# Maxima seven steps ahead, side work regrouped over the steps, and ring waits counted per bank in a fused cross-attention block

## What was changed

Maxima are made seven steps ahead instead of six; their transpose comes at the end of the second step of a group and not within the third, and its result is sent in the third step and not in the fourth. The other units move: both halves of an input transpose in one step, statistics and normalisation spread differently, layer-norm outputs in steps 9 and 10, output projection in steps 11 and 12. In the batches that stand outside the loop (the first four and last four of the program) a unit waits for the last unit that really used its bank, and not for the one that the full pattern would have there. At the start the weights are split after the first tokens and the small vectors are loaded on another queue; TensorE waits for one constant fewer. The transposes and the layer norm of the first feed-forward turn are issued within the last batch, and the output projection of the last batch goes from turn 1 to turn 3, its inversion and scaling from turn 0 to turns 1 and 2.

```diff
--- before.py
+++ after.py
...
-    LEAD = KC + 2
...
+    IN_AT = {1: "k", 3: "q"}
+    V_AT = {2: 0, 4: 1, 5: 2, 6: 3}
+    OUT_AT = {9: "k", 10: "q"}
+    WO_AT = {11: 0, 12: 1}
+    P_AT = {13: ("k", 0), 14: ("k", 1), 15: ("q", 0)}
...
@@ -82,22 +98,21 @@
     for s in range(STEPS):
...
-        m_places += [(("m", s, k), q_off) for k in range(2)]
-        if s % KC == 2:
-            m_places.append((("mt", s), int(s + 2 >= STEPS)))
-        m_places += [(("m", s, k), q_off) for k in (2, 3)]
+        m_places += [(("m", s, k), q_off) for k in range(HG)]
+        if s % KC == 1:
+            m_places.append((("mt", s), int(s + 3 >= STEPS)))
         if s == 0:
...
-        if 1 <= s <= 4:
-            e_places.append((("v", s - 1), 1))
-        if 4 <= s <= 7:
-            e_places.append((("in", "kkqq"[s - 4], s % 2), 2))
-        if s in (9, 12):
-            e_places += [(("out", "kq"[s // 12], t), 2) for t in range(CT)]
-        if s in (10, 11):
-            m_places.append((("wo", s - 10), -1))
-        if s >= 13:
-            e_places.append((("p", "kkq"[s - 13], (s - 13) % 2), 2))
+        if s in IN_AT:
+            e_places += [(("in", IN_AT[s], half), 2) for half in range(2)]
+        if s in V_AT:
+            e_places.append((("v", V_AT[s]), 1))
+        if s in OUT_AT:
+            e_places += [(("out", OUT_AT[s], t), 2) for t in range(CT)]
+        if s in WO_AT:
+            m_places.append((("wo", WO_AT[s]), -1))
+        if s in P_AT:
+            e_places.append((("p",) + P_AT[s], 2))
...
     def free(self, b, name):
-        return self.through(b, self.at[name] - self.size)
+
+        i = self.at[name] - self.size
+        if whole(b):
+            while self.place(b, i)[0] >= B_FIRST and not self.used(*self.place(b, i)):
+                i -= self.size
+        return self.through(b, i)
+
+    def place(self, b, i):
+        return b + i // len(self.places), i % len(self.places)
...
                 def batch(b, par):
+                    if whole(b) and b == -1:
+                        for g in range(NG - 1):
+                            fill_stack(0, g, 0)
                     if on(b):
                         fill_stack(b, NG - 1, par)
                     if on(b - 1):
                         store_pv(b - 1, NG - 1)
                         load_ctx(b - 1)
-                        store_inverse(b - 1)
-                    if on(b + 1):
-                        fill_stack(b + 1, 0, 1 - par)
-                    if on(b):
-                        store_pv(b, 0)
-                    if on(b - 1):
-                        spread_inverse(b - 1)
                     if on(b + 3):
                         load(b + 3, "k")
                         load(b + 3, "q")
-                    if on(b + 1):
+                    if on(b - 1):
+                        store_inverse(b - 1)
+                    if on(b + 1) and not zero(b + 1):
+                        fill_stack(b + 1, 0, 1 - par)
+                    if on(b - 1):
+                        spread_inverse(b - 1)
+                    if on(b):
+                        store_pv(b, 0)
+                    if on(b + 1) and not zero(b + 1):
                         fill_stack(b + 1, 1, 1 - par)
                     if on(b):
                         store_pv(b, 1)
-                    if on(b + 1):
+                    if on(b + 1) and not zero(b + 1):
                         fill_stack(b + 1, 2, 1 - par)
...
                 batches(sp, batch)
+                store_pv(B - 1, NG - 1)
                 load_r(2, 0)
-                store_pv(B - 1, NG - 1)
                 load_ctx(B - 1)
+                load_r(3, 1)
                 store_inverse(B - 1)
                 spread_inverse(B - 1)
+                store(0)
+                load_r(4, 0)
+                store(1)
+                load_r(5, 1)
+                store(2)
+                sp.wait_ge(r_stored, (B - 1) * DMA)
                 store_r(B - 1)
-                load_r(3, 1)
-                store(0)
-                with sp.Fori(1, B // 2 - 1) as i:
+                sp.wait_ge(r_stored, B * DMA)
+                with sp.Fori(2, B // 2 - 1) as i:
...
@@ -502,15 +530,16 @@
                         inv_std(b + 2, "k")
                         if not early(b + 2):
                             normalise(b + 2, "k")
+                        inv_std(b + 2, "q")
                     if on(b - 1):
                         scale_ctx(b - 1)
                         split_ctx(b - 1)
-                    if on(b + 2):
-                        inv_std(b + 2, "q")
-                        if not zero(b + 2):
-                            for name in "kq":
-                                for t in range(CT):
-                                    split_ln(b + 2, name, par, t)
+                    if on(b + 2) and not zero(b + 2):
+                        for name in "kq":
+                            for t in range(CT):
+                                split_ln(b + 2, name, par, t)
+                    if zero(b + 2):
+                        pool.wait_ge(ln_lo_done["q"], CT)
...
+                def split_weights():
+                    act.wait_ge(weights, 4 * DMA)
...
-                        if s % KC == 3:
+                        if on(b):
+                            exp(b, s, 1)
+                        if s % KC == 2:
                             place_max(b, s - 1)
                         if on(b):
-                            exp(b, s, 1)
                             exp(b, s, 2)
...
+                        if s in IN_AT and on(b + 2):
+                            take_tok(b, IN_AT[s], 0)
+                            take_tok(b, IN_AT[s], 1)
+                        if s == 4 and zero(b + 2):
+                            split_weights()
+                            act.wait_ge(vectors, 7 * DMA)
+                        if s in V_AT and on(b + 1):
+                            take_v(b, V_AT[s], 1 - par)
+                        if s in OUT_AT and on(b + 2):
+                            for t in range(CT):
+                                take_ln(b, OUT_AT[s], par, t)
+                        if s in P_AT and on(b + 2):
+                            take_proj(b, *P_AT[s])
+                        if is_last(b) and s == 12:
                             take_tok_f(0, 0)
                             take_tok_f(0, 1)
+                        if is_last(b) and s == 15:
+                            take_ln_f(0)
...
-                for dst, v in ((gq, ln_q_g), (bq, ln_q_b), (gk, ln_kv_g), (bk, ln_kv_b),
-                               (gf, ffn_g), (bf, ffn_b), (b2_col, b2)):
-                    act.dma_start(dst, v.rearrange("(t p) -> p t", p=P),
-                                  allow_slow_non_contiguous=True).then_inc(weights, DMA)
-                act.wait_ge(weights, 11 * DMA)
...
+                act.wait_ge(consts, 2)
+                act.activation(rstd["q"][:, :], neg_half[:, :], ACT.Copy)
...
-                take_ln_f(0)
                 turns(act, turn)
...
-                def normalise(n, name):
+                def normalise(n, name, c):
                     dve.wait_ge(rstd_step[name], n * 2 + 2)
-                    for c in range(KC):
-                        dve.tensor_scalar(tok[name][:, c, :], tok[name][:, c, :], mv[name][:, c, 0:1],
-                                          rstd[name][:, c:c + 1], ALU.subtract, ALU.mult
-                                          ).then_inc(normed[name], 1)
+                    dve.tensor_scalar(tok[name][:, c, :], tok[name][:, c, :], mv[name][:, c, 0:1],
+                                      rstd[name][:, c:c + 1], ALU.subtract, ALU.mult
+                                      ).then_inc(normed[name], 1)
...
@@ -821,46 +865,42 @@
                     prep, first = on(b + 2), zero(b + 2)
                     for s in range(STEPS):
                         row_max(b, s, 0)
+                        if prep and s in (2, 4):
+                            token_stats(b + 2, "kq"[s // 4], 0)
+                        if prep and s in (7, 8):
+                            normalise(b + 2, "q", 2 * s - 14)
                         row_max(b, s, 1)
-                        if s % KC == 2:
-                            split_max(b, s)
+                        if prep and s in (7, 8):
+                            normalise(b + 2, "q", 2 * s - 13)
                         if s in (0, 1) and zero(b + 1):
                             split_proj("q", s)
-                        if prep and s in (5, 7):
-                            token_stats(b + 2, "kq"[s // 7], 0)
-                        if prep and s in (6, 8):
-                            token_stats(b + 2, "kq"[s // 8], 1)
-                        if prep and s == 11:
-                            normalise(b + 2, "q")
                         row_max(b, s, 2)
+                        if prep and s in (2, 4):
+                            token_stats(b + 2, "kq"[s // 4], 1)
```

(142 more changed lines are left out.)

25 lines of the change are left out of this document (10 added, 15 removed).

## The program it belongs to

```python
# x, ctx: (16, 256, 512) float32; C = 256, H = 16 heads of DH = 16
q  = layer_norm(transpose(x   + pos_enc), ln_q_g,  ln_q_b)     # (16, 512, 256)
kv = layer_norm(transpose(ctx + pos_enc), ln_kv_g, ln_kv_b)
Q, K, V = split(q @ Wq), split(kv @ Wk), split(kv @ Wv)
attn = einsum('bhqd,bhkd->bhqk', Q, K) / sqrt(DH)
y    = merge(einsum('bhqk,bhkd->bhqd', softmax(attn), V)) @ Wo
r    = y + q
h    = layer_norm(r, ffn_ln_g, ffn_ln_b)
out  = transpose(gelu(h @ W1 + b1, exact) @ W2 + b2 + r)
```

## Where the time went without the edit

| | before |
|---|---|
| median of 3 runs (lowest, highest) | 1305.18 us (1302.08, 1315.98) |
| the profiled execution, its time | 1314.33 us |
| its span | 1312.5 us |
| busy TensorE matmuls / weight loads | 1196.2 us (91%) / 630.8 us (48%) |
| busy VectorE / ScalarE / GpSimd | 945.9 us (72%) / 853.8 us (65%) / 559.4 us (43%) |
| granted TensorE clock, mean | 0.965 |

### Its profile

One profiled execution on the slowest core, in us unless ns is written; L12 is line 12 of the kernel. 1 busy time (PEld: TensorE's weight loads), 2 busy tenths in 40 slices (PEclk: granted clock), 3 DMA queues, 4 the chain that ended last, 5 costly groups with the idle time before them and its releaser, 6 DMA issues. The chain is left out here.

```text
span 1312.5 us, 24885 instructions
## 1 busy us (share of the span) xinstructions
PE 1196.2 (91%) x6656; PEld 630.8 (48%) x6656; DVE 945.9 (72%) x1876; ACT 853.8 (65%) x1578; POOL 559.4 (43%) x546
## 2 busy tenths in 40 slices
PE   2789989999999989999999999989997986999998
PEld 1544444444444434444444444444443334788887
DVE  5369787777788777878787878787877635566664
ACT  2237767676767666767676767767675565576764
POOL 5063454546373736373746455454621123122221
PEclk9999999899999899999989999999999587999999
DMA  3254464545354453545453544464446201222221
GB/s 112 48 98 99 100 150 104 140 103 142 96 134 118 111 130 100 144 109 133 104 131 98 131 112 120 113 141 113 119 102 177 62 33 59 97 77 83 91 69 65
DMA packets 69974, 140.04 MB, mean 107 GB/s; under 512 B 16625, under 2 KB 20209, under 8 KB 67825
## 3 DMA queue, kind: packets, MB, share of 16 engines
q1 hardware_dynamic: 64576, 136.88, 39.9%
q10 hardware_dynamic: 5296, 2.11, 0.6%
HBM read 45.10 MB, written 34.08 MB: 60 GB/s over the span
## 5 line engine op out<-in xcount | busy, mean ns | idle before, releaser
L772 DVE TENSOR_REDUCE neg_max<-m_ps 128x1 f32<-128x512 f32 x1024 | 652.9, 682 | 186.5 <-PE m_ps L1004 164.3
L576 ACT ACTIVATE probs<-e_ps 128x512 f32<-128x512 f32 x1024 | 563.6, 604 | 261.9 <-PE e_ps L1015 224.9
L1004 PE MATMUL m_ps<-stacks 48*128 48x512 f32 x1024 | 405.2, 472 | 18.8 <-DVE neg_max L772 17.4
L1015 PE MATMUL e_ps<-stacks 50*128 50x512 f32 x1024 | 390.2, 461 | 28.6 <-DMA stacks<-m_parts 23.2
L1015 PEld LDWEIGHTS e_ps<-stacks 50*128 50x128 f32 x1024 | 163.9, 192 | 278.9 <-ACT probs L576 160.8
L1024 PE MATMUL pv_ps<-probs,v_ones 128*32 128x512 f32 x2048 | 286.6, 633 | 5.0 <-ACT probs L576 4.5
L1004 PEld LDWEIGHTS m_ps<-stacks 48*128 48x128 f32 x1024 | 167.0, 192 | 51.5 <-DVE neg_max L772 48.7
L443 POOL TENSOR_SCALAR rstd_k<-mv_k 128x4 f32<-128x4 f32 x16 | 3.7, 230 | 304.7 <-DVE mv_k L735 304.7
L652 ACT ACTIVATE stacks<-e_ps,b_col 128x512 fp32r<-128x512 f32 x64 | 44.3, 692 | 62.3 <-PE e_ps L1092 62.0
L1024 PEld LDWEIGHTS pv_ps<-probs,v_ones 128*32 128x32 f32 x2048 | 41.1, 110 | 87.8 <-issue 43.7
L475 POOL TENSOR_TENSOR parts<-full_kq,parts 128x512 fp32r<-128x512 f32 x60 | 77.1, 1285 | 9.1 <-POOL parts L473 0.5
(11 more groups left out here) (110 smaller groups left out, 1589.8 us busy)
## 6 DMA issues: line engine op xcount, KB each, us to landing
stacks<-parts SPq DMA_DIRECT2D x384, 128.0 KB, 3.8
ctx_scratch<-pv_sb SPq DMA_DIRECT2D x64, 256.0 KB, 3.4
kv_in<-in_ctx_dram SPq DMA_DIRECT2D x16, 512.0 KB, 6.5
x_in<-in_x_dram SPq DMA_DIRECT2D x16, 512.0 KB, 4.0
q_res<-ln_q SPq DMA_DIRECT2D x16, 512.0 KB, 4.6
ctx_raw<-ctx_scratch SPq DMA_DIRECT2D x32, 256.0 KB
inv_sum<-inv_scratch SPq DMA_DIRECT2D x32, 256.0 KB
r_scratch<-r_out SPq DMA_DIRECT2D x16, 512.0 KB, 4.0
```

Source lines behind the costliest of these rows:

```text
L576: act.activation(probs[:, s % 2, j, :], e_ps[ER.bank(("e", s, k))][:, :], ACT.Exp, scale=SCALE).then_inc(e_taken, 1)
L772: dve.tensor_reduce(neg_max[:, g % 2, col:col + 1], m_ps[MR.bank(unit)][:, :], AX_X, ALU.max, negate=True).then_inc(m_taken, 1)
L1004: pe.matmul(m_ps[MR.bank(unit)][:, :], q_rows[:, c * P:(c + 1) * P], k_rows, start=True, stop=True).then_inc(m_made, 1)
L1015: pe.matmul(e_ps[ER.bank(unit)][:, :], k_rows[:, c * P:(c + 1) * P], q_rows, start=True, stop=True).then_inc(e_made, 1)
```

## A guess before measuring

TensorE was taken to bound the kernel, with its waits and slower clock to win back, not work. Terms made 46 us, less 5 us for new waits: 1305 - 41 = 1264 us, range 1240 to 1292.

## Timing with the edit

Change in run time: -5.2%.

| | before | changed |
|---|---|---|
| median of 4 runs (lowest, highest), us | 1310.58 (1302.08, 1327.1) | 1238.16 (1233.34, 1249.07) |
| profiled execution, span, us | 1312.5 | 1247.3 |
| first exponential of batch 0 at, us | 91.5 | 70.7 |
| from there to the first exponential of batch 15, us | 926.6 | 897.4 |
| from there to the end of the last exponential, us | 62.5 | 53.4 |

The ratio of the changed kernel to the kernel before is 0.9479, with a 95% interval of 0.9376 to 0.9583: faster, by 5.2%. It is taken from the means of the runs without the 1327.1 us one of the kernel before, which showed the slower state of the chip, and so it is not the ratio of the medians. The two profiles differ by 65.2 us: 20.8 in the start, 29.2 in batches 0 to 14, 9.1 in batch 15, 6.1 in the feed-forward.

What follows compares the result with a forecast made beforehand.

Steps and rivals of the forecast that it cites:

- The placed maxima: TensorE's 23.2 us of waits for maxima placed by DMA: sending them about 2 us earlier was to win back 16 us.
- The maximum banks: Waits of maximum scores for a freed bank, 17.4 us in 40: no VectorE normalisation burst, paired statistics and transposes, 5 us.
- The output projection: Its 12.0 us wait for the scaled context: a step later, GpSimd sooner, last one two turns later, 9 us won.
- The start: Before the batches: waits on a memset and on tokens, partly hidden behind the loads, were to give 8 us.
- the two reasons named: At the start: 10.6 us on a memset TensorE need not await, 7.8 us on tokens behind the weight split.
- The seam: Passage to the feed-forward: transposes, deviation, normalising and gain in series would go under the last steps, 8 us won.
- The wait behind the busy DMA queue: A 6.91 us wait, said to shrink but stay, since the feed-forward loads stand where they stood.
- Slower through paired units: Paired units keep maximum banks full: 22 us more over 16 batches, nothing won, 1327 us; slower by over 1%: 0.05.

## Afterwards

### Why the prediction had the direction and undersized the gain

The prediction was a time of 1264 us with a range of 1240 to 1292 us, 41 us less than before. The median is 1238.16 us, 72.4 us less than the 1310.58 us of the same set of runs (67.0 us less than the 1305.18 us known then), and 1.8 us below the low end of that range. The direction and the bound, TensorE's hold-ups and not its work, were right. The main cause of the gain is the new placing of the units around the scores and maxima, 1.8 to 1.9 us in each batch, and next to it the start; it is not the longer lead of the maxima: with the new lead alone in the old kernel the time was 1299.65 us (ratio 0.9919), with everything new but the lead 1247.48 us (ratio 0.9499), with both 1238.16 us (0.9479). By the medians the lead is worth some 10 us of the 72; the intervals of the last two ratios overlap widely. By stages of the two profiles the gain is 29.2 us in batches 0 to 14, 20.8 in the start, 9.1 in the last batch and 6.1 behind it. That the median lies only 1.8 us outside the range is in part luck, since the terms missed in both directions.

**The placed maxima, sized at 16 us: too much, and for a part of it the wrong reason.** The waits for maxima arriving by DMA fell from 23.2 to 15.8 us, 7.4 us. In the old kernel they stood ahead of the third group in 13 of 16 batches; now waits stand ahead of the second in 11 and of the third in 9. Why the half step more did not end more of them was not tested. What the prediction did not see is that taking the transpose of the maxima out from between the products and the next scores gives 0.21 us four times a batch, 0.83 us a batch, and the whole lead is worth 0.7 to 0.9 us a batch. It also did not see what the lead takes back. TensorE now waits 1.5 to 1.8 us ahead of the first scores of batches 4, 6, 8 and 10, the first ones of the later turns of the loop, 6.7 us in all. With the new lead alone in the old kernel it is 1.3 to 1.9 us there, and with the old lead none; there 0.7 to 1.1 us of waiting for a projection stand in the same step of these batches, 2.8 us in all in the old kernel. What the new waits are for is not shown. And with the old lead the first exponential of the changed kernel came at 65.5 us, 5.2 us earlier.

**The maximum banks, sized at 5 us: hidden in the busy time.** The listed waits stayed at 17 us (17.4 and 17.2), and yet the new places saved 1.8 to 1.9 us a batch at full clock, or 27 to 29 us over 15 batches as an estimate. With the lead that would be 39 us and not the 29.2 us between the profiles; the changed kernel's had 54.6 us at half clock in that stretch, the one before 36.6 us. A wait of a matmul for a free bank is listed only where nothing else runs on TensorE; beside a score matmul that is still running it lengthens the busy time instead. Of the 29.2 us that batches 0 to 14 became shorter, the listed waits account for 13.4 us (51.5 to 38.1 us) and shorter busy time for 15.2 us. In the kernel before, VectorE normalised the tokens of q in one burst in step 11, here of batch 10:

```profile
756.57 0.68 DVE L772 TENSOR_REDUCE neg_max<-m_ps 128x1 f32<-128x512 f32 x1
757.17 2.35 DVE L740 TENSOR_SCALAR tok_q<-tok_q,mv_q,rstd_q 128x256 f32<-128x256 f32 x4
759.44 1.28 DVE L772 TENSOR_REDUCE neg_max<-m_ps 128x1 f32<-128x512 f32 x2
```

and TensorE's next maxima stood behind it in step 12:

```profile
758.89 0.49 PE L1015 MATMUL e_ps<-stacks 50*128 50x512 f32 x1
760.17 0.50 PE L1004 MATMUL m_ps<-stacks 48*128 48x512 f32 x1 [0.79 <-DVE neg_max L772]
760.51 0.40 PE L1015 MATMUL e_ps<-stacks 50*128 50x512 f32 x1
...
761.19 1.07 PE L1024 MATMUL pv_ps<-probs,v_ones 128*32 128x512 f32 x8
```

The listed wait is 0.79 us, while the first two pairs of score and maximum matmuls took 2.30 us (758.89 to 761.19 us) in place of 0.67 us, 1.63 us more. In six of batches 2 to 13 no wait is listed in this place at all, and the two pairs still took 0.98 to 1.34 us; the mean is 1.73 us. The new places bring this to 0.67 us in every batch, and step 7, behind the old statistics, from 1.39 to 0.67 us. They give back 0.66 us in step 8 (0.80 to 1.46): the normalisation now stands two by two in steps 7 and 8, beside TensorE steps without a side unit. Step 9 behind them stayed long (1.64 before, 1.75 now). Which of the new places is worth how much, and what the new order of DMA issues and of GpSimd's work does beside them, was not isolated further.

**The output projection, sized at 9 us: about right.** 12.0 us of waits for the scaled context are all gone (with the new lead alone 11.7 us stayed), 5.1 us of them in the feed-forward, where the last projection now stands two turns later. The feed-forward gave back a part: TensorE's waits for normalised tokens rose from 5.3 to 9.5 us, 1.1 us of them now within the last batch.

**The start, sized at 8 us: it gave 20.8 us, and the two reasons named make little of it.** The memset was mostly hidden behind the loads: the first transposes only moved from 10.55 to 9.16 us. The weight split was said to hold up the tokens of q, and did not: with it put back in front the first projection began 1.7 us and the first maxima 1.6 us later, and the first exponential came at 70.4 us against 70.7. The tokens of q had waited for something else. In the kernel before GpSimd added positions for batch 1

```profile
24.72 2.80 POOL L438 TENSOR_TENSOR kv_in<-kv_in,pe_tab 128x1024 f32<-128x1024 f32 x1
27.48 2.52 POOL L438 TENSOR_TENSOR x_in<-x_in,pe_tab 128x1024 f32<-128x1024 f32 x1
```

just while VectorE split the layer norm of k, with the normalisation of q behind it:

```profile
24.17 0.43 DVE L747 CAST ln_parts_k<-ln_k 128x512 fp32r<-128x512 f32 x1 [0.94 <-ACT ln_k L592]
24.63 0.69 DVE L750 TENSOR_TENSOR ln_parts_k<-ln_k,ln_parts_k 128x512 fp32r<-128x512 f32 x1
25.24 2.57 DVE L747 CAST ln_parts_k<-ln_k 128x512 fp32r<-128x512 f32 x1
27.84 2.71 DVE L750 TENSOR_TENSOR ln_parts_k<-ln_k,ln_parts_k 128x512 fp32r<-128x512 f32 x1
30.47 1.37 DVE L740 TENSOR_SCALAR tok_q<-tok_q,mv_q,rstd_q 128x256 f32<-128x256 f32 x4
```

With that order back (weights first, q normalised behind the splits of k, GpSimd not held) the first maxima began 5.6 us later and the first exponential came at 74.8 us, 4.1 us later. With the old ring counts on top it came at 80.5 us, 5.7 us later still, with the same 20.5 us at half clock in both. The old counts alone moved the first maxima by 0.75 us only, since these waited for the first fill in any case; the first exponential even came earlier, at 67.9 us, with 13.7 us at half clock in place of 27.3 (the whole kernel took 1236.28 us). The remaining 11.0 us up to 91.5 us are in part clock: with the new lead alone in the old kernel, which leaves this order as it was, the first exponential came at 86.0 us, and four matmuls of a projection of the first preparation took 1.20 us where they took 2.07 us before. The rest is left to the old unit places and the old order of the fills in the first two preparations, which no run separates. The trace of the kernel before shows both: the first fill is issued at 50.49 us, but the two next ones only behind the loads of the next batch, at 64.14 us, and TensorE, behind four input transposes with a wait of 0.69 us at most of them, begins the maxima at 67.18 us.

**The seam, sized at 8 us: right at the seam, and partly given back.** The first product of the feed-forward stood 8.8 us behind the last exponential (1080.58 to 1089.38 us); now it comes 1.4 us behind it (1021.46 to 1022.90 us). But the tokens of the next turn now come with a wait of 3.9 us, where it was 1.4 us before, and the whole stage behind the last exponential became only 6.1 us shorter, although 5.1 us of waits for the scaled context went there as well:

```profile
1021.52 1.07 PE L1067 MATMUL pv_ps<-probs,v_ones 128*32 128x512 f32 x8 [1.16 <-ACT probs L605]
1022.90 1.16 PE L1131 MATMUL e_ps<-ln_parts_k,parts 128*128 128x512 f32 x4 [0.32 <-issue]
...
1034.34 1.97 PE L1117 MATMUL m_ps<-ident,tok_k 128*128 128x128 f32 x8 [3.92 <-DVE tok_k L917]
```

**The wait behind the busy DMA queue, said to stay: it went.** In the kernel before the maxima of the first group of the last batch were issued at 1009.73 us, behind loads of 512 KB each for the feed-forward issued from 1007.21 us on, and TensorE waited 5.0 us. In the changed kernel they are issued from 962.95 us on, just before those loads (963.19 us), and no wait there exceeds 1.3 us. With the old lead in the changed kernel a wait of 4.3 us is back, and with the new lead alone in the old kernel it is 1.2 us, so this is the lead. In the latter the maxima were issued 1.0 us behind the loads (1012.07 against 1011.06 us), so the time ahead of the scores counts as well as the order. The prediction had looked at where the loads stand in their own queue and not at what overtakes them from the other one. The Trainium skill, page "DMA: Bandwidth & Descriptors", section "Queues, rings and completion order", states that each DMA engine takes turns between the queues that have work for it, packet by packet; the trace agrees in so far as the small transfer took 6.9 us to land beside the loads.

The last batch then took 53.4 us and not 62.5 us, with a granted clock of 1.00 (2.4 GHz) against 0.69, since half clock (1.2 GHz) held from 1015.6 to 1046.3 us in the profile of before and again from 1070.2 us on. The wait is not shown to be what brought that: with the 4.3 us wait back in the changed kernel the last batch took 53.5 us at 0.97, and with a wait of 1.2 us in the old kernel 56.6 us at 0.85.

**Slower through paired units: did not happen.** The steps with four statistics or two evictions at once (1 to 4) had their first two pairs at 0.66 to 0.72 us. The longest ones stand in steps 8 and 9, behind the normalisation in steps 7 and 8.

### What to carry to other kernels

On an engine whose instructions overlap, read hold-ups from the distances between starts, step by step, against the shortest distance seen for the same sequence, and leave out steps at half clock; the list of waits showed less than half of what the middle gave here (13.4 of 29.2 us). Single profiles are no better than their clock: from the first exponential to that of batch 15 the changed kernel took 897.4 us with 54.6 us at half clock, and with only its start put in another order 887.8 us with 41.0 us. Do not give an engine that empties a ring its side work in one burst: 2.35 us of it cost the next step 1.06 us on the mean. Spread over two steps in which TensorE has no side unit it still cost 0.66 us; a better place was not tried. Keep small odd-shaped matmuls out of a regular run of others, where one cost 0.21 us. A wait in a start-up phase is not worth its length: undo it alone and together with its neighbours, as here, where the ring counts moved the first maxima by 0.75 us alone and by 5.5 us behind another order.

### What the runs showed of the hardware

- A GpSimd addition and a VectorE split of the same moment did not share: VectorE's cast took 2.57 us against 0.43 us, its subtraction 2.71 us against 0.69 us, each about as long as one addition of GpSimd (2.80 and 2.52 us). The Trainium skill, page "SBUF — State Buffer", section "SBUF: two separate sides", says that the port pair shared by the two engines is held for a whole instruction by the one that starts first, while the other is blocked, and that this concerns VectorE instructions in a two-port mode or with two SBUF inputs; the trace agrees in so far as both ended just behind an addition (27.81 and 30.55 us against 27.52 and 30.00 us). It also showed up in the changed kernel, where the addition now meets the split of the first projection (1.88 and 2.77 us for a cast and a subtraction).
- Within the 6.4 us in which TensorE stood for the first fill (up to 42.59 us), the granted clock of the changed kernel fell to half, for 27.3 us, in which four matmuls of a projection took 2.07 us, and 1.20 us after it. With the old ring counts, where it stood 0.3 to 0.7 us at a time instead, half clock came later, at 47.1 us, and for 13.7 us. First the windows view of that stretch, then TensorE's timeline in and behind it:

```profile
39.50:66.80 27.30, 21.60 (x53) 11.63 (x53) 17.00 (x31) 3.71 (x5) 14.37 (x13) 0.50 0.76 146
```

```profile
64.00 2.07 PE L1006 MATMUL e_ps<-ln_parts_k,w_split_k 128*128 128x512 f32 x4
...
68.55 1.20 PE L1006 MATMUL e_ps<-ln_parts_q,w_split_q 128*128 128x512 f32 x4
```

In the profile of before four such matmuls also took 2.07 us from 34.80 us on and 1.20 us at 86.04 us, while the granted clock reads 1.00 for its first 83.8 us: in the start, the durations tell the clock better than that column.
